# A context turned once: the first attention stores it, the rotary attention loads it

### Which function is being tuned?

```python
def L0_xattn(ctx, latents, mask, ...):          # first attention, 8 heads of 64
    xn = (ctx - mu) * rsqrt(var + 1e-5) * ln_x_g + ln_x_b
    ...
def L3_xattn(ctx, latents, ...):                # rotary attention, 8 heads of 64
    xn = layer_norm(ctx, gamma_x, beta_x); ln = layer_norm(latents, gamma_l, beta_l)
    q = ln @ Wq; kv_x = xn @ Wkv; kv_l = ln @ Wkv
    k = concat(rope(k_x), k_l); v = concat(v_x, v_l)
    out = softmax(q k^T / sqrt(d)) v @ Wo
x = x + L0_xattn(ctx, layernorm(x), mask)
...                                             # nine further stages
x = x + L3_xattn(ctx, layernorm(x))
...                                             # L3_attn, L3_ffn
```

### What does the change do?

In the first attention ScalarE makes one more copy of every chunk of the turned context, for batches 1 to 15, into `xhatT`, and SyncE stores the batch to DRAM (`context_turned`). The rotary attention loads that into `staged`; ScalarE applies gain and shift there by column and rounds to `keys_hi`. Its TensorE turns remain for batch 0 alone. GpSimd writes gain and shift straight into `rows`, the gain in the last tile of the batch before and the shift in the first tile of the batch itself, and ScalarE's copy to `rows` falls away. In the opening of the single-head attention 16 products of the identity are left of 24, in that of the stage after it 22 of 40.

```diff
 # column_attention_stage
+                        sp.wait_ge(turned_kept, len(CTX_CHUNKS) * (b + 1))
+                        sp.dma_start(core.ctx_turned[b + 1], xhatT[:]).then_inc(turned_stored, 16)
                 load_rows(BATCHES - 1)
+                sp.wait_ge(turned_stored, 16 * (BATCHES - 1))
...
                 if normed:
-                    round_chunk(b, c, take()).then_inc(hi_ready, 1)
+                    bank = take()
+                    if c == 0 and b >= 2:
+                        act.wait_ge(turned_stored, 16 * (b - 1))
+                    c0, n = CTX_CHUNKS[c]
+                    nc.scalar.copy(xhatT[:, c0:c0 + n], bank[:, 0:n]).then_inc(turned_kept, 1)
+                    round_chunk(b, c, bank).then_inc(hi_ready, 1)
 # rotary_attention_stage, SyncE
+            def load_turned(b):
+                sp.dma_start(staged[:], core.ctx_turned[b]).then_inc(staged_loaded, 16)
...
-                if b + 3 < BATCHES:
-                    sp.wait_ge(gained_ready, b + 3)
-                    load_context(b + 3)
+                if b + 2 < BATCHES:
+                    sp.wait_ge(keys_split, NC * (b + 1))
+                    load_turned(b + 2)
+                    sp.wait_ge(rows_scaled, b + 1)
+                    load_context(b + 2)
 # TensorE
-                        elif between is not None and not last:
-                            turn_context(*after, between)
 # ScalarE
             def keep_context(pair, parity, c):
                 c0, n = CTX_CHUNKS[c]
-                done = NC * (pair * 2 + parity - 1) + c
-                if done >= 2:
-                    act.wait_ge(keys_split, done - 1)
-                bank = take()
-                emptied(nc.scalar.copy(turned[:, c % 2, 0:n], bank[:, 0:n]))
+                part = staged[:, c0:c0 + n]
+                if c == 0:
+                    act.wait_ge(staged_loaded, 16 * (pair * 2 + parity))
+                nc.scalar.activation(part, part, ACT.Identity, bias=shift_col[:], scale=gain_col[:])
                 act.drain()
-                nc.scalar.copy(keys_hi[:, parity, c0:c0 + n], turned[:, c % 2, 0:n]).then_inc(keys_rounded, 1)
+                nc.scalar.copy(keys_hi[:, parity, c0:c0 + n], part).then_inc(keys_rounded, 1)
...
-                    if t == R - 1 and not last:
-                        keep_rows(*after)
 # GpSimd
-                    if t == R - 2 and not no_context:
-                        scale_context(b + 2, parity)
-                    if t == R - 1 and not no_context:
-                        shift_context(parity)
+                    if t == 0 and b:
+                        shift_rows(b)
+                    if t == R - 1 and not last:
+                        scale_rows(b + 1)
 # single_head_stage, projected_mlp_stage
-            keep_clock_pe(nc, core, sums[:, 0:2 * P], 24)
+            keep_clock_pe(nc, core, sums[:, 0:2 * P], 16)
...
-            keep_clock_pe(nc, core, bank[1][:, 0:2 * P], 40)
+            keep_clock_pe(nc, core, bank[1][:, 0:2 * P], 22)
```

More of the change, by code:

```diff
@@ L303, in column_attention_stage @@
         if normed:
-            raw = s.sb("raw", [P, 2, CT, D])
+            raw, xhatT = s.sb("raw", [P, 2, CT, D]), s.sb("xhatT", [P, CTX])
             moments, mean_var = s.sb("moments", [P, 2, CT, 6]), s.sb("mean_var", [P, CT, 2])
@@ L328, in column_attention_stage @@
         ctx_loaded = [s.sem(f"ctx_loaded{i}") for i in range(2)] if normed else first_loads.ctx_loaded
-        if not normed:
+        if normed:
+            turned_kept, turned_stored = s.sem("turned_kept"), s.sem("turned_stored")
+        else:
             ctx_rounded, ctx_split = s.sem("ctx_rounded"), s.sem("ctx_split")
@@ L1124, in rotary_attention_stage @@
         rows = s.sb("rows", [P, 2, KT, D])
-        turned, asked = s.sb("turned", [P, 2, BANK]), s.sb("asked", [P, BANK])
+        staged, asked = s.sb("staged", [P, CTX]), s.sb("asked", [P, BANK])
         keys_hi, keys_lo = s.sb("keys_hi", [P, 2, WIDE], F32R), s.sb("keys_lo", [P, 2, WIDE], F32R)
@@ L1133, in rotary_attention_stage @@
         xhat = s.sb("xhat", [P, CT, D])
-        gained = s.sb("gained", [P, 2, CT, D])
-        gains = s.sb("gains", [P, 4, D])
+        gains, gain_col, shift_col = s.sb("gains", [P, 4, D]), s.sb("gain_col", [P, 1]), s.sb("shift_col", [P, 1])
         fold_vo = s.sb("fold_vo", [P, NH, D])
@@ L1157, in rotary_attention_stage @@
         cleared, ctx_loaded = s.sem("cleared"), s.sem("ctx_loaded")
-        first_turned = s.sb("first_turned", [P, CTX])
+        staged_loaded = s.sem("staged_loaded")
         first_banks = (bank_a, sums, score[:, 2 * BANK:3 * BANK], score[:, 3 * BANK:4 * BANK])
-        gained_ready, rows_ready = s.sem("gained_ready"), s.sem("rows_ready")
+        rows_scaled, rows_ready = s.sem("rows_scaled"), s.sem("rows_ready")
         own_loaded = [s.sem(f"own_loaded{i}") for i in range(2)]
@@ L1212, in _ @@
                 load(gains[:, n, :], w[src].partition_broadcast(P), gains_loaded)
+            with nc.allow_non_contiguous_dma("columns"):
+                load(gain_col[:], column(w["gamma_x"]), gains_loaded)
+                load(shift_col[:], column(w["beta_x"]), gains_loaded)
             with nc.allow_non_contiguous_dma("head halves"):
@@ L1223, in _ @@
             load(wo_rows[:], w["Wo"].rearrange("(t p) d -> p t d", p=P), late_loaded)
-            sp.wait_ge(gained_ready, 1)
+            sp.wait_ge(first_gained, NC)
             load_context(1)
@@ L1227, in _ @@
             load_own(0)
-            sp.wait_ge(gained_ready, 2)
-            load_context(2)
+            sp.wait_ge(first_split, NC)
+            load_turned(1)
             for b in range(BATCHES - 1):
@@ L1254, in filled @@
                 lane[which].next()
[L1256 to L1266, removed]
             def make_queries(pair):
@@ L1315, in sum_context @@
                     pe.wait_ge(a_free, turned)
-                    pe.wait_ge(rows_ready, b + 1)
+                    if b:
+                        pe.wait_ge(rows_ready, b)
+                    else:
+                        pe.wait_ge(first_gained, NC)
                     pe.wait_ge(own_loaded[parity], 16 * (pair + 1))
@@ L1336, in batch @@
             def batch(pair, parity, first=False, last=False):
-                before, after = preceding(pair, parity, 0)[0:2], following(pair, parity, R - 1)[0:2]
+                before = preceding(pair, parity, 0)[0:2]
                 turned = lane["A"].count()
@@ L1385, in first_context @@
             def first_context(c):
[L1387 to L1390, removed]
+                pe.wait_ge(first_gained, c + 1)
                 c0, n = CTX_CHUNKS[c]
@@ L1393, in first_context @@
                     size = tile_of_keys[k][1]
-                    turn = nc.tensor.transpose(first_banks[c][:, k * P - c0:k * P - c0 + size], gained[0:size, 0, k, :],
+                    turn = nc.tensor.transpose(first_banks[c][:, k * P - c0:k * P - c0 + size], rows[0:size, 0, k, :],
                                                core.ident[0:size, 0:size])
@@ L1478, in place_queries @@
                 kept.then_inc(queries_kept, 1)
-            def keep_rows(pair, parity):
-                act.wait_ge(gained_ready, pair * 2 + parity + 1)
-                nc.scalar.copy(rows[:, parity, 0:CT, :], gained[:, parity]).then_inc(rows_ready, 1)
             def exps(pair, parity, t):
@@ L1560, in first_context @@
                 act.wait_ge(first_full, c + 1)
-                nc.scalar.copy(first_turned[:, c0:c0 + n], first_banks[c][:, 0:n]).then_inc(first_kept, 1)
+                nc.scalar.copy(staged[:, c0:c0 + n], first_banks[c][:, 0:n]).then_inc(first_kept, 1)
                 nc.scalar.copy(keys_hi[:, 0, c0:c0 + n], first_banks[c][:, 0:n]).then_inc(first_rounded, 1)
+            act.wait_ge(gains_loaded, GAINS)
             act.wait_ge(w_loaded, LOADS)
@@ L1572, in _ @@
             place_queries(0)
-            keep_rows(0, 0)
             batch(0, 0, first=True)
@@ L1598, in _, with scale_rows, shift_rows @@
             pool.wait_ge(gains_loaded, GAINS)
-            def scale_context(b, parity):
+            def scale_rows(b):
                 pool.wait_ge(ctx_loaded, 32 * (b + 1))
                 if b > 1:
-                    pool.wait_ge(rows_ready, b - 1)
-                nc.gpsimd.tensor_tensor(gained[:, parity], xhat[:], over_tiles(gains[:, 0, :], CT), ALU.mult)
+                    pool.wait_ge(sums_done, GROUPS * (b - 1))
+                nc.gpsimd.tensor_tensor(rows[:, b % 2, 0:CT], xhat[:], over_tiles(gains[:, 0, :], CT), ALU.mult).then_inc(rows_scaled, 1)
                 pool.drain()
-            def shift_context(parity):
-                nc.gpsimd.tensor_tensor(gained[:, parity], gained[:, parity], over_tiles(gains[:, 1, :], CT), ALU.add)\
-                    .then_inc(gained_ready, 1)
+            def shift_rows(b):
+                nc.gpsimd.tensor_tensor(rows[:, b % 2, 0:CT], rows[:, b % 2, 0:CT], over_tiles(gains[:, 1, :], CT), ALU.add)\
```

(20 more changed lines are left out.)

### What does the profiler show before the change?

The page is one execution under the profiler, slowest core; times in us unless marked ns, Lnnn a source line. Parts: engine busy times, 40 slices in busy tenths (PEclk is TensorE's granted clock), DMA queues, the critical chain, the costliest instruction groups (busy, mean ns, idle before and its releaser), DMA issues. The chain is left out here.

```text
span 2767.4 us, 43589 instructions
## 1 busy us (share of the span) xinstructions
PE 2582.4 (93%) x16423; PEld 2159.1 (78%) x16423; DVE 1769.8 (64%) x3649; ACT 1589.7 (57%) x2786; POOL 1376.6 (50%) x1094
## 2 busy tenths in 40 slices
PE   5999999898999999999988878998999999999878
PEld 4899998686999999999987756885677777777647
DVE  7878885455555555555545435428888888888572
ACT  3888887234766666666643232425666666666432
POOL 0878776111767666777722000206665666666140
PEclk9999999999999999999999999999999999999999
DMA  4233331022011111111006081203000000000000
GB/s 114 81 102 96 87 98 38 15 58 64 25 37 37 37 36 37 37 37 37 13 6 184 4 257 34 62 1 81 25 14 25 26 13 25 14 25 2 3 1 8
DMA packets 209436, 130.94 MB, mean 47 GB/s; under 512 B 22720, under 2 KB 201424, under 8 KB 209232
## 3 DMA queue, kind: packets, MB, share of 16 engines
q1 hardware_dynamic: 209232, 128.22, 16.3%
HBM read 113.51 MB, written 13.64 MB: 46 GB/s over the span
## 5 line engine op out<-in xcount | busy, mean ns | idle before, releaser
L847 POOL TENSOR_TENSOR L_xattn_held<-L_xattn_held,L_xattn_shift 128x512 f32<-128x512 f32 (+1 forms) x613 | 783.3, 1318 | 242.7 <-ACT L_xattn_shift L769 242.7
L575 PEld LDWEIGHTS L_xattn_acc<-L_xattn_rows,L_xattn_held 128*128 128x128 f32 (+2 forms) x5120 | 618.3, 192 | 37.0 <-DVE L_xattn_mixed L954 13.6
L575 PE MATMUL L_xattn_acc<-L_xattn_rows,L_xattn_held 128*128 128x129 f32 (+2 forms) x5120 | 629.5, 276 | 5.2 <-DVE L_xattn_mixed L954 5.2
L975 DVE TENSOR_TENSOR L_xattn_running<-L_xattn_ring,L_xattn_running 128x512 f32<-128x512 f32 (+1 forms) x384 | 263.8, 687 | 257.4 <-PE L_xattn_ring L557 247.1
L759 ACT ACTIVATE L_xattn_held<-L_xattn_held 128x512 f32<-128x512 f32 (+2 forms) x640 | 400.6, 631 | 0.2
L1618 POOL TENSOR_TENSOR L_xattn_projected<-L_xattn_along,L_xattn_crossed 128x512 f32<-128x512 f32 (+1 forms) x256 | 271.5, 1072 | 256.1 <-DVE L_xattn_crossed L1685 254.1
L752 ACT COPY L_xattn_held<-L_xattn_ring 128x512 f32<-128x512 f32 (+1 forms) x416 | 243.3, 585 | 210.6 <-DVE L_xattn_running L975 189.9
L555 PE MATMUL L_xattn_ring<-L_xattn_queries_hi,L_xattn_keys_hi 128*128 128x512 f32 (+2 forms) x640 | 282.2, 441 | 4.0 <-DVE L_xattn_keys_lo L875 2.0
L557 PE MATMUL L_xattn_ring<-L_xattn_queries_hi,L_xattn_keys_lo 128*128 128x512 f32 (+2 forms) x640 | 254.3, 397 | 0.0
L556 PE MATMUL L_xattn_ring<-L_xattn_queries_lo,L_xattn_keys_hi 128*128 128x512 f32 (+2 forms) x640 | 253.6, 396 | 0.0
L1322 PE MATMUL L_xattn_sums<-L_xattn_probT,L_xattn_rows 128*128 128x256 f32 (+2 forms) x896 | 242.7, 382 | 0.6 <-ACT L_xattn_mixed L1507 0.6
(11 more groups left out here) (525 smaller groups left out, 4856.0 us busy)
## 6 DMA issues: line engine op xcount, KB each, us to landing
first_loads_fresh<-in_ctx_turned SPq DMA_DIRECT2D x16, 800.5 KB, 4.3
opening_keysT<-in_ctx_turned SPq DMA_DIRECT2D x8, 1601.0 KB, 7.6
L_xattn_raw<-in_ctx SPq DMA_DIRECT2D x16, 768.0 KB
context_normalised<-L_xattn_fresh SPq DMA_DIRECT2D x16, 768.0 KB
L_xattn_rows<-context_normalised SPq DMA_DIRECT2D x16, 768.0 KB
L_xattn_rows<-in_ctx SPq DMA_DIRECT2D x16, 768.0 KB
opening_rows<-in_ctx SPq DMA_DIRECT2D x16, 768.0 KB
L_xattn_xhat<-context_normalised SPq DMA_DIRECT2D x16, 768.0 KB
```

The source lines that it names most:

```text
L575: mm = nc.tensor.matmul(acc[:, c // 2, c % 2 * WIDE:(c % 2 + 1) * WIDE], held[0:n, u % 2, k, c * P:(c + 1) * P], rows[0:n, b % 2, k, :], s ...
L847: nc.gpsimd.tensor_tensor(tile, tile, shift[0:keys_of_tile[k]], ALU.subtract).then_inc(shifted, 1)
L975: seen = nc.vector.tensor_tensor(most, bank, most, ALU.max)
```

### How fast was the old version?

| what | value |
|---|---|
| time, median of 3 | 2768.2 us |
| profiled execution: its own time / span of the profile | 2769.61 us / 2767.4 us |
| TensorE matmul busy | 2582.4 us (93%) |
| VectorE busy | 1769.8 us (64%) |
| ScalarE busy | 1589.7 us (57%) |
| GpSimd busy | 1376.6 us (50%) |
| TensorE clock granted, mean share of full speed | 0.979 |

### What did the forecast say?

TensorE was taken to set the pace in the rotary attention and to bind in the first attention too. Sum: 2768.2 - 33 (rotary) - 10.6 (openings) + 8 (first attention) = 2732.6 us; predicted 2733, range 2716 to 2754.

### Faster or slower?

| what | before | after |
|---|---|---|
| time, median | 2769.32 us (4 runs, 2767.07 to 2771.59) | 2753.25 us (4 runs, 2752.5 to 2755.97) |
| profiled execution: its time / span | 2769.61 / 2767.4 us | 2753.06 / 2751.2 us |
| TensorE clock granted, mean share of full speed | 0.979 | 0.979 |

A forecast was written before the change was run, and what follows sets the result against it.

The forecast's parts named there:

- TensorE sets the pace: Rotary attention: TensorE, busy 9 tenths or more, binds; removing 195 context transposes saves 41 us at most, 33 counted.
- GpSimd's work there shrinks or is spread more evenly: Rotary attention: ScalarE's and GpSimd's work shrinks or is spread more evenly, so neither should take over; no separate size.
- The openings, -10.6 us: Single-head stage and the next: 8 fewer products save 4.1 us; with 22 of 40, z decides, about 6.5 us go.
- The first attention, +8 us: First attention: ScalarE's added copies, 2.0 us x 15 = 30 us, and later rows; 8 us counted lost.
- The rows were forecast about 4 us later: First attention: the store stands ahead of the next rows load; about 4 us later, mostly within the exponentials' slack.
- The other side, 2784 us by later shifts of GpSimd: First attention: later rows push GpSimd, then ScalarE, behind TensorE; 60 us lost against 44 gained; slower by over 0.2%: 0.07.

### Why was the prediction half right?

**The main cause.** The kernel became 16 us faster mainly because of the openings: with the 8 and 18 products of the identity put back and everything else of the change kept it took 2766.63 us, against 2766.95 for the kernel before (ratio 0.9997 [0.9987, 1.0007]), so the products are worth 13.4 us by the medians of the runs, 11.2 by the lengths of the two stages in eight traces. The moved context shortens the rotary attention by 13.1 us and lengthens the first attention by 8.3. What is left of it in the time lies between 0 (by the run with the products put back) and 5 us (by these stages); the runs do not settle it.

**The step that failed: "TensorE sets the pace" of the rotary attention, -33 us.** The prediction read TensorE's busy slices of 9 tenths as a limit, and took the busy time of the 195 removed turns of the context, with their waits, for time saved (41 us at most, 33 counted). The stage got 13.1 us shorter. Direction and place were right; the term was more than twice too large. A tile here is the work on one head pair of one batch, its period the time from one reciprocal of VectorE to the next, and a plain tile is one that never held a turn of the context. These are the windows of a plain tile in three kernels (start and end, length, then busy time and count of PE, PEld, DVE, ACT and POOL, granted clock, DMA share, GB/s). The kernel after:

```profile
2097.30:2107.80 10.50, 10.04 (x50) 7.37 (x49) 9.53 (x17) 7.58 (x14) 6.37 (x8) 1.00 0.02 5
```

The same with 4 of 14 row-sum products left out in each tile, 0.86 us less for TensorE by their distance (0.58 by the busy time of the windows, in which some records are missing):

```profile
2096.90:2107.40 10.50, 9.46 (x45) 6.45 (x45) 9.54 (x18) 7.53 (x13) 6.38 (x8) 1.00 0.02 4
```

The same with halved maxima, 0.88 us less for VectorE:

```profile
2091.40:2101.90 10.50, 10.05 (x50) 7.38 (x50) 8.67 (x17) 7.52 (x14) 6.38 (x8) 1.00 0.02 5
```

The tile takes 10.5 us in all three, and the two thinned kernels took 2755.28 and 2753.01 us, where the kernel after takes 2753.25. In the kernel before, the thinned row sums left the plain tiles at 10.5 us too: the limit was there before the change, in the half of the tiles that held no turns and that the prediction did not look at.

**What does set the tile** is a ring through three engines. The kernel after, timeline of one tile:

```profile
2097.31 0.69 DVE L1677 TENSOR_TENSOR L_xattn_along<-L_xattn_bank_p,L_xattn_rot_cos 128x512 f32<-128x512 f32 x1
...
2103.16 0.69 DVE L1679 TENSOR_TENSOR L_xattn_crossed<-L_xattn_bank_p,L_xattn_rot_sin 64x512 f32<-64x512 f32 x1
...
2103.93 1.69 POOL L1614 TENSOR_TENSOR L_xattn_projected<-L_xattn_along,L_xattn_crossed 128x512 f32<-128x512 f32 x2 [0.84 <-DVE L_xattn_crossed L1679]
...
2105.26 1.35 PE L1302 MATMUL L_xattn_score<-L_xattn_projected,L_xattn_queries 128*128 128x512 f32 x4 [0.46 <-POOL L_xattn_projected L1614]
...
2106.45 0.60 PE L1314 MATMUL L_xattn_bank_a<-all_ident,L_xattn_prob 128*128 128x128 f32 x4
2106.65 0.83 DVE L1687 TENSOR_REDUCE L_xattn_peak<-L_xattn_score 128x1 f32<-128x641 f32 x1 [0.58 <-PE L_xattn_score L1302]
...
2106.80 0.48 PE L1290 MATMUL L_xattn_bank_p<-L_xattn_keys_hi,L_xattn_wk_hi 128*128 128x512 f32 x1
...
2107.35 0.39 PE L1292 MATMUL L_xattn_bank_p<-L_xattn_keys_lo,L_xattn_wk_hi 128*128 128x512 f32 x1
...
2107.55 0.21 DVE L1689 TENSOR_SCALAR L_xattn_neg_peak<-L_xattn_peak 128x1 f32<-128x1 f32 x1
...
2107.78 0.69 DVE L1677 TENSOR_TENSOR L_xattn_along<-L_xattn_bank_p,L_xattn_rot_cos 128x512 f32<-128x512 f32 x1
```

From its start at 2097.31 VectorE needs 6.54 us for three wide chunks of keys, to 2103.85. GpSimd adds the third chunk and TensorE can begin its last scores at 2105.26 (1.41 us). Behind the scores, in TensorE's fixed order, stand a turn and the three products that project the next tile's first chunk, and VectorE starts on that chunk at 2107.78 (2.52 us). Together 10.47 us, the period. The last stretch has a second branch of the same length: VectorE's second maximum waits 0.58 us for the same scores and is done, with its scaling, at 2107.76, when the projection ends at 2107.74. So halving the maxima shortens one of two branches and gives nothing, and both stand behind GpSimd's addition. TensorE's row sums and most of its turns lie beside the ring; taking them away only makes an engine wait longer for the next. When GpSimd added only half of that third chunk (0.55 us less on an engine that was busy for 6.37 of 10.50 us) the tile went to 9.9 us and the kernel to 2731.33 us, 22 us less. In that run VectorE goes from one tile into the next without a wait, and TensorE is busy for all of the 9.9 us, so the work of either may be what ends there; no run tried that. The prediction had also said that GpSimd's work there shrinks or is spread more evenly and that it should not take over. It did not shrink (1376.6 us busy in the whole kernel before, 1377.5 after), and it had no need to take over, as it was on the ring already.

What the removed turns cost shows in the tiles that held them: 2.3 us in each pair of batches, 17 us in seven and a half pairs, of which the stage shows 13. The stretch ahead of the first reciprocal took 1.9 us more, which repeats (33.1 to 34.1 us in five traces with the changed rotary attention, 30.8 to 32.3 in three without). The first tile took 13.3 us instead of 11.8, which is not shown to come from the change: three more runs of the changed code have 13.3 us there too, but one has 10.5, and the kernel before with ScalarE's copies added has 13.2. By the trace the 2.3 us were mostly a wait. The turns went through the one bank that the probabilities use, and ScalarE had to empty it before and after each. In the kernel before, two steps of that (a wait of 0.44 us for ScalarE's copy behind a turn):

```profile
2049.24 0.58 ACT L1464 COPY L_xattn_turned<-L_xattn_bank_a 128x512 f32<-128x512 f32 x1 [0.80 <-PE L_xattn_bank_a L1264]
2049.88 0.43 PE L1308 MATMUL L_xattn_bank_a<-all_ident,L_xattn_prob 128*65 128x128 f32 x2 [0.44 <-ACT L_xattn_turned L1464]
```

How much of the 2.3 us is such waiting and how much the turns' own time in the ring was not taken apart by a run of its own; thinning other TensorE work in the kernel before did not shorten these tiles (11.5 us), which speaks for the waiting.

The Trainium skill, "Perfetto Trace Analysis", section "Identifying the Most-Contended Engine", says that TensorE's matmul busy share is no good measure of how close a kernel is to the engine's limit, because pipelined matmuls look smaller in a trace, and that its headroom is to be judged by the share of its weight loads or by the arithmetic done; this case agrees as far as the loads go, since in the rotary attention of the kernel after a matmul share of 95% (627 of 660 us) went with a load share of 70% (462) and with no limit in TensorE's work. The same section says to optimise the engine of the highest occupancy first, and here the measurement differs: VectorE, at 88% of the same stretch, gave nothing when relieved, and GpSimd, at 65%, gave 22 us.

**The openings, -10.6 us: right.** They gave 13.4 us by the runs and 11.2 by the traces. In the first, 8 products were priced at 0.51 us each, 4.1 us; the time to the turn fell by 5.1 us, from 12.1 to 7.0. Some 1.7 us of this are luck: the granted clock was 0.86 of the full 2.4 GHz over that stretch before and 1.00 after, and that does not follow the number of products. With all 24 it was 1.00 in the run with ScalarE's copies alone, where they took 10.61 us; with 16 it was 0.80 in the runs with thinned row sums and with halved maxima, where they took 8.84 us. At 1.00 on both sides the cut is worth 10.61 - 7.15 = 3.5 us. In the second opening 6.5 us were forecast because `z` would decide after the cut; `z` does decide now, but the first turn needs only its first half, and 7.8 us were saved, from 17.3 to 9.6.

**The first attention, +8 us: right, the size in part by luck.** The forecast took 8 of the 30 us of ScalarE's added copies, without a row for that share. The stage is 8.3 us longer (9.3 and 11.2 in two other traces with the same code there). With ScalarE's copies alone it was 5.6 to 6.3 us longer, which leaves 2 to 5 for the store and the later rows. So 27 us of copies, on an engine at 8 tenths, cost 6. The rows were forecast about 4 us later. Half-way through GpSimd's scaling does start 5 us later (254.17 to 259.20 us), but that is the lag of the whole stage by then, which grows from batch to batch: GpSimd's wait just ahead of it went from 6.08 to 6.20 us.

**The other side, 2784 us by later shifts of GpSimd, did not come about.** GpSimd's wait for the rows grew by 18 us between 60 and 470 us, from 121.8 to 139.6, not by 60, and only 8.3 us arrived at the end of the first attention.

### What carries over to other kernels?

Before a removed operation is priced at its duration, look at the same loop's iterations that do not contain it: their period is the floor that the others can fall to (10.5 us here, against 11.5 with the turns, whatever the busy shares say). Where that floor is above every engine's own busy time, walk one iteration by its releasers until the same instruction comes round again; only work on that ring shortens it, and where it has two branches of the same length, only work ahead of both. And measure parts of a change that lie in different stages apart from each other: a small cut in two openings carried 11 to 13 of the 16 us gained here, while the large rearrangement gave 13 us in one attention and took 8 in another.

### What did the runs show of the hardware?

- GpSimd's addition of 128x512 float32 took 1.28 us here where one of VectorE's tensor operations of that width took 0.69. On the ring that goes through both, 0.55 us less of it made the tile 0.6 us shorter, though the engine was busy for only 6.37 of 10.50 us.
- From the start of a GpSimd addition to the start of the TensorE product that needs those columns passed 1.33 us, of which 1.28 are the addition: this hand-over from engine to engine took 0.05 us.
- In the first opening 48 products of the identity took 0.256 us each (12.29 us) with a mean granted clock of 0.86, and 32 took 0.223 us each (7.15 us) at 1.00; put back, the 48 took 12.29 us again, at 0.86. The number of products did not decide this: 48 took 10.61 us at 1.00 in the run with ScalarE's copies alone, and 32 took 8.84 us at 0.80 in two runs of the changed kernel with less work in the rotary attention. In the kernel before the clock stood at 0.50, the lower of the two levels, from 1572 to 1574 us, behind a stretch from 1568 to 1570 us in which TensorE was busy for 0.06 us; in the kernel after it stayed at 1.00 behind one from 1582 to 1584 us with 0.38 us.
